# A binarised two-convolution block: the second clip moved to GpSimd in two halves, and a one-pass rounding to float16

### What is the reference?

```python
def bconv3x3(x, w): # both inputs reduced to +1 / -1, zero padding of 1
    return conv(binarize(x), binarize(w), padding=1)

x_act, x_idle = x[:, :128], x[:, 128:]
out = clip(bn1(bconv3x3(x_act, w1)) + x_act, -1, 1)
out = channel_shuffle(concat([out, x_idle + move0_bias]))
x_act2, x_idle2 = out[:, :128], out[:, 128:]
out = clip(bn2(bconv3x3(x_act2, w2)) + x_act2, -1, 1)
return channel_shuffle(concat([out, x_idle2 + move1_bias]))
```

### What does the change do?

GpSimd takes over the clip of the second result from VectorE. It does it for every image in two halves: the lower half after `sum_low`, the upper after `sum_up`; VectorE's order of these two sums is turned round accordingly. ScalarE's two rounding passes become one: it scales by `GRID / RADIX` (GRID is 2^-24) and writes float16, whose steps for such small numbers are 2^-24. The factor GRID is taken back out in `unpack`, now bfloat16, and in a gain of its own, `gain_low`. The radix goes from 2047 to 1536.

```diff
-RADIX = 2047.0
-ROUNDER = 1.5 * 2.0 ** 23
+RADIX = 1536.0
+GRID = 2.0 ** -24
...
-        rounded = [sb(f"rounded{k}", [P, HPIX], fp32) for k in (1, 2)]
-        unpack = sb("unpack", [P, P], fp16)
+        unpack = sb("unpack", [P, P], mybir.dt.bfloat16)
...
 def sum_low ...
-                                               scalar=gain[:, k:k + 1], in1=rows(tile, HROWS, HROWS),
+                                               scalar=gain_low[:, k:k + 1], in1=rows(tile, HROWS, HROWS),
...
+            link(nc.vector.tensor_scalar(gain_low, inv, 2.0 / GRID, None, ALU.mult))
...
                     if in_halves(last):
                         sum_low(1, tile, last)
-                        clip(1, rows(tile, HROWS, HROWS), (low_summed, last))
                         sum_up(1, tile, last)
-                        clip(1, rows(tile, 0, HROWS), (up_summed, last))
                         continue
+                    sum_low(1, tile, last)
                     sum_up(1, tile, last)
-                    sum_low(1, tile, last)
                 if ahead is not None:
                     take_lower(0, main[slot], 0.0, ahead)
-                if last is not None:
-                    clip(1, tile[:, :], (low_summed, last), (up_summed, last))
                 if ahead is not None:
                     pack(0, ahead)
...
-            def round_low(k, n):
-                act_engine.wait_ge(conv_ready[k], n + 1)
-                nc.scalar.activation(chunk_view(rounded[b][:, :]), bank_view(b), ACT.Copy, bias=ROUNDER,
-                                     scale=1.0 / RADIX).then_inc(rounded_ready[k], 1)
-            def narrow_low(k, n, reused):
-                act_engine.wait_ge(rounded_ready[k], n + 1)
+            def round_low(k, n, reused):
+                act_engine.wait_ge(conv_ready[k], n + 1)
                 b, users = buffers(k, n)
                 if reused:
                     act_engine.wait_ge(low_summed[b], users)
                     act_engine.wait_ge(up_ready[b], users)
-                nc.scalar.activation(low_conv[b][:, :], rounded[b][:, :], ACT.Copy, bias=-ROUNDER,
-                                     scale=1.0).then_inc(low_ready[k], 1)
+                nc.scalar.activation(chunk_view(low_conv[b][:, :]), bank_view(b), ACT.Copy, bias=0.0,
+                                     scale=GRID / RADIX).then_inc(low_ready[k], 1)
...
-                        act_engine.wait_ge(clipped[1], ended(last, part))
+                        if part == 0:
+                            act_engine.wait_ge(clipped_low, last + 1)
+                        if part == len(parts) - 1:
+                            act_engine.wait_ge(clipped[1], last + 1)
...
         def _(pool):
-            ... fill=-RADIX
+            ... fill=-RADIX / GRID
+            def clip_half(part, summed, n):
+                pool.wait_ge(summed[1], n + 1)
+                return nc.gpsimd.tensor_scalar(part, part, high[:, 1:2], low[:, 1:2], ALU.min, ALU.max)
+
+            pool.wait_ge(s_params, 1)
+            for n in range(IMAGES):
+                tile = main[n % MAIN_SLOTS]
+                clip_half(rows(tile, HROWS, HROWS), low_summed, n).then_inc(clipped_low, 1)
+                clip_half(rows(tile, 0, HROWS), up_summed, n).then_inc(clipped[1], 1)
```

More of the change, by code:

```diff
@@ L137, in binary_block @@
         bias, gain, low, high = (t[:, 2 * k:2 * k + 2] for k in range(5, 9))
+        gain_low = t[:, 30:32]
         shift = t[:, 18:19]
@@ L167, in binary_block @@
         conv_ready = [sem(f"conv_ready{k}") for k in (1, 2)]
-        rounded_ready = [sem(f"rounded_ready{k}") for k in (1, 2)]
         low_ready = [sem(f"low_ready{k}") for k in (1, 2)]
@@ L173, in binary_block @@
         clipped = [sem(f"clipped{k}") for k in (1, 2)]
+        clipped_low = sem("clipped_low")
         moved = sem("moved")
@@ L484, in _ @@
             act_engine.wait_ge(s_params, 1)
-            def round_low(k, n):
+            def round_low(k, n, reused):
                 act_engine.wait_ge(conv_ready[k], n + 1)
-                b = buffers(k, n)[0]
-                nc.scalar.activation(chunk_view(rounded[b][:, :]), bank_view(b), ACT.Copy, bias=ROUNDER,
-                                     scale=1.0 / RADIX).then_inc(rounded_ready[k], 1)
-            def narrow_low(k, n, reused):
-                act_engine.wait_ge(rounded_ready[k], n + 1)
                 b, users = buffers(k, n)
@@ L513, in _ @@
                 if now is not None:
-                    round_low(0, now)
-                    narrow_low(0, now, reused=not isinstance(now, int) or now > 0)
+                    round_low(0, now, reused=not isinstance(now, int) or now > 0)
                 if leaving is not None:
@@ L525, in _ @@
                         if part == 1 and is_last(before):
-                            round_low(1, before)
-                            narrow_low(1, before, reused=True)
-                        act_engine.wait_ge(clipped[1], ended(last, part))
+                            round_low(1, before, reused=True)
+                        if part == 0:
+                            act_engine.wait_ge(clipped_low, last + 1)
+                        if part == len(parts) - 1:
+                            act_engine.wait_ge(clipped[1], last + 1)
                         nc.scalar.activation(done, done, ACT.Identity,
@@ L532, in _ @@
                 if before is not None and not is_last(before):
-                    round_low(1, before)
-                    narrow_low(1, before, reused=last is not None)
+                    round_low(1, before, reused=last is not None)
         @block.gpsimd
@@ L540, in _ @@
             pool.wait_ge(s_unpack0, 1)
-            nc.gpsimd.affine_select(out=unpack[:, :], in_=unpack[:, :], compare_op=ALU.not_equal, fill=-RADIX,
+            nc.gpsimd.affine_select(out=unpack[:, :], in_=unpack[:, :], compare_op=ALU.not_equal, fill=-RADIX / GRID,
                                     base=0, pattern=[[-1, P]], channel_multiplier=1).then_inc(s_unpack, 1)
```

### What does the profiler show before the change?

The page is one execution under the profiler, slowest core; times in us unless marked ns, Lnnn a source line. Parts: engine busy times, 40 slices in busy tenths (PEclk is TensorE's granted clock), DMA queues, the critical chain, the costliest instruction groups (busy, mean ns, idle before and its releaser), DMA issues. The chain is left out here.

```text
span 588.6 us, 6925 instructions
## 1 busy us (share of the span) xinstructions
PE 473.1 (80%) x2560; PEld 253.6 (43%) x2560; DVE 535.3 (91%) x418; ACT 422.7 (72%) x228; POOL 1.3 (0%) x9
## 2 busy tenths in 40 slices
PE   0668988998888987998789798798789779789681
PEld 0324544554444544554345354354445445344340
DVE  6257999999999999998999999999999899999984
ACT  1254787787877787787678767687776777877955
POOL 0000000000000000000000000000000000000000
PEclk9977999999998999899789999799999889899995
DMA  8938877999999999999999999999999999998795
GB/s 300 425 152 306 317 282 280 382 375 388 348 396 349 387 361 376 381 372 389 348 378 363 361 363 380 374 381 370 362 364 360 356 391 370 361 410 324 273 383 218
DMA packets 24280, 206.80 MB, mean 351 GB/s; under 512 B 3280, under 2 KB 3280, under 8 KB 12240
## 3 DMA queue, kind: packets, MB, share of 16 engines
q1 hardware_dynamic: 24272, 206.72, 92.3%
HBM read 103.95 MB, written 102.76 MB: 351 GB/s over the span
## 5 line engine op out<-in xcount | busy, mean ns | idle before, releaser
L436 PE MATMUL conv<-packed,signs 128*128 128x392 f16 x2304 | 436.9, 346 | 92.9 <-DVE main L325 70.9
L436 PEld LDWEIGHTS conv<-packed,signs 128*128 128x128 f16 x2304 | 228.4, 101 | 290.3 <-issue 125.5
L511 ACT ACTIVATE high<-main,t 128x3136 f32<-128x3136 f32 x32 | 93.1, 2909 | 58.0 <-DVE main L332 57.4
L530 ACT ACTIVATE main<-main,t 128x3136 f32<-128x3136 f32 (+1 forms) x34 | 93.7, 2755 | 51.3 <-DVE main L332 51.3
L490 ACT ACTIVATE rounded<-conv 128x1568 f32<-128x1568 f32 x64 | 93.8, 1465 | 48.9 <-PE conv L436 48.8
L325 DVE SCALAR_TENSOR_TENSOR main<-conv,t,main 128x1568 f32<-128x1568 f32 x64 | 118.3, 1848 | 11.4 <-PE conv L446 11.3
L332 DVE TENSOR_SCALAR main<-main,t 128x3136 f32<-128x3136 f32 (+1 forms) x66 | 122.8, 1860 | 0.3
L317 DVE SCALAR_TENSOR_TENSOR main<-low_conv,t,main 128x1568 f32<-128x1568 f16 x64 | 118.1, 1845 | 4.3 <-ACT low_conv L500 4.3
L500 ACT ACTIVATE low_conv<-rounded 128x1568 f16<-128x1568 f32 x64 | 96.7, 1511 | 2.0
L310 DVE TENSOR_TENSOR packed<-upper,lower 128x1680 f16<-128x1680 f16 x64 | 65.9, 1030 | 9.8 <-PE conv L436 9.4
L446 PE MATMUL conv<-low_conv,unpack 128*128 128x392 f16 x256 | 55.6, 341 | 12.9 <-ACT low_conv L500 12.9
(11 more groups left out here) (32 smaller groups left out, 5.6 us busy)
## 6 DMA issues: line engine op xcount, KB each, us to landing
main<-x SPq DMA_DIRECT2D x32, 1568.0 KB, 9.6
out<-main SPq DMA_DIRECT2D x30, 1568.0 KB, 14.9
pass<-x SPq DMA_DIRECT2D x32, 784.0 KB, 10.8
main<-x SPq DMA_DIRECT2D x32, 784.0 KB, 10.2
out<-high SPq DMA_DIRECT2D x32, 784.0 KB, 11.8
out<-pass SPq DMA_DIRECT2D x32, 784.0 KB, 15.5
out<-main SPq DMA_DIRECT2D x4, 784.0 KB, 3.3
main<-w SPq DMA_DIRECT2D x2, 576.0 KB, 7.3
```

What stands on the lines that cost most here:

```text
L436: ins = nc.tensor.matmul(conv[b][:, chunk * BANK:chunk * BANK + CHUNK], signs[k][:, tap * P:(tap + 1) * P], window[:, :, 0:SIDE], start=(t ...
L511: nc.scalar.activation(high_tile[slot][:, :], main[main_slot(it, c - 1)[0]][:, :], ACT.Identity, bias=high_add).then_inc(moved, 1)
L530: nc.scalar.activation(done, done, ACT.Identity, bias=clip_bias[:, 1:2]).then_inc(out_final, 1)
```

### How fast was the old version?

| | before |
|---|---|
| time, median of 3 | 593.15 us (588.77 to 596.88) |
| profiled execution: time, span | 590.39 us, 588.6 us |
| VectorE (DVE) busy | 535.3 us, 91% |
| TensorE (PE) busy | 473.1 us, 80% |
| ScalarE (ACT) busy | 422.7 us, 72% |
| GpSimd (POOL) busy | 1.3 us |
| DMA, share of 16 engines' span | 92.3%, 206.72 MB |
| mean granted TensorE clock | 0.938 |

### What was predicted before the run?

VectorE and the DMA engines bound the steady part. Of 61 us taken off VectorE little can show: 13 us net if GpSimd blocks, about 20 us under the DMA cap otherwise; likeliest 8 us, so 585 us, range 571 to 606.

### Faster or slower?

The edit cost 0.53% of the run time.

The changed kernel took 593.14 us (median of 20 runs, 589.42 to 597.11) against 589.88 us for the kernel before (20 runs, 585.57 to 596.88). The ratio is 1.0053, 95% interval 1.0028 to 1.0078: half a per cent slower, though VectorE lost one clip per image and ScalarE one pass of two. The profiled execution took 591.68 us with a span of 589.6 us. Times are medians of all executions, while ratios and intervals leave out those more than 1.5% above the fastest of the same kernel, so that a ratio can differ a little from that of two medians.

The account below looks back on a forecast made before the run.

Parts of the forecast that it names:

- the way to a slower kernel that the prediction named: Each GpSimd clip takes 3 us and blocks VectorE throughout: 42 us, 635 us; slower by over 2% given 0.18.
- VectorE's wait for the four matmuls: Way from convolution to sum: VectorE waits 1.5 us in 200 for it, and ScalarE's saving shortens it.
- ScalarE's pass: ScalarE is not the limit; its saving shortens the way from convolution to sum and the kernel's end by about 1.5 us.
- The estimate of 1.5 us for a half: GpSimd's half clip, estimated from two small selects; the first can run beside the 1.85 us sum from PSUM.
- The prediction's net saving of 0.4 us an image: VectorE's net gain if GpSimd's second half clip holds it up for its length; 13 us in all.
- The cap by the loads: Steady part at 0.98 of the DMA engines' time: DMA caps the gain at about 20 us if GpSimd doesn't block.
- the floor of 572 us: 206.8 MB at 375 GB/s are 551 us, plus some 20 us for the ends, where the DMA is partly idle.

### Why the forecast of a gain was wrong

The forecast was 585 us, a gain of 8 us on the 593.15 us known then (the median of three runs). Over 20 runs of each, the kernel before took 589.88 us and the changed one 593.14 us: a small loss, 1.0053 of the time before (1.0028 to 1.0078). The range of 571 to 606 us covers the time, but that is luck: the way to a slower kernel that the prediction named was GpSimd's clips blocking VectorE throughout, and that is not what cost. Point by point:

**The main cause: the order of two sums.** The change put `sum_low` of the second result ahead of its `sum_up`. `sum_up` is what frees TensorE: from its end, 16 matmuls of the convolution and four correcting ones (`unpack`) must run before VectorE's next `sum_up`, the one of the first result. This round trip took 3.75 us with TensorE at full clock and 5.08 us where it started at half. Before, VectorE filled it with 5.35 us of other work; afterwards it has 2.0 us, stretched to 3.3 us by GpSimd, and waits for the rest. The time for one image is then this round trip plus the rest of VectorE's work, 16.52 us or about 17.9 us, whatever is done inside the round trip: the same two values came with the clip on GpSimd, with the clip on VectorE, and with GpSimd clipping only 8 of 1568 columns. With the clip on VectorE and GpSimd idle, turning the sums round moved the ratio from 0.989 to 1.0075; with the clip on GpSimd, putting them back moved it from 1.0053 to 0.9909. That is some 8 to 11 us either way.

**The step that failed.** The prediction went by VectorE's load: work taken off an engine that is busy throughout gives time back, less what GpSimd's hold on VectorE and the DMA keep. It said that every TensorE wait on VectorE follows from VectorE's order, and then never asked what the new order does to the wait in the other direction. It took VectorE's wait for the four matmuls from the kernel before, 1.5 us between 200 and 400 us, as something that could only shrink. In the changed kernel it was 12.1 us there, and 43.1 us for 11.3 us over the span; the turned sums aren't in its sum at all. The row to read was there: TensorE waited 70.9 us for `sum_up` in the page before, the largest wait between two engines in it.

**ScalarE's pass was worth more than said.** It was put at about 1.5 us at the end. With the one-pass rounding alone the kernel took 0.989 of the time before (0.980 to 0.998, 4 runs). While the pipeline fills, VectorE stands waiting, and the pass is on the way from convolution to sum: its first three such waits fell from 9.8 to 4.9 us. In the steady part it was worth nothing, as said: 16.36 us for an image in both, as long as no load holds it.

**GpSimd's clip.** The estimate of 1.5 us for a half was near: 1.64 us beside the sum from PSUM, as the prediction had it. The second half, beside VectorE's work on SBUF operands, took 2.33 us and stretched `pack`, VectorE's `tensor_tensor` that builds TensorE's input, from 1.03 to 2.31 us. The Trainium skill ("SBUF — State Buffer", "Who interferes with whom") says that a VectorE instruction with two SBUF inputs contends with a GpSimd instruction that reads SBUF; the trace agrees, as `pack` has two and grows by 1.28 us, while the sum from PSUM stays at 1.85 us. In the changed kernel this cannot be seen in the time, since the stretch lies inside a wait: with GpSimd clipping 8 of 1568 columns, `pack` lost 36 us, the wait won 36 us, and the ratio was no better, 1.0105 (1.0022 to 1.0189). The prediction's net saving of 0.4 us an image is what the kernel with the old order shows while no load holds it, 16.36 to 15.99 us, but not the 13 us that it added up to. That lasted for seven images, and over the run the clip on GpSimd brought nothing that can be measured: 0.9909 (0.9865 to 0.9954) with it, 0.989 without, both with the one-pass rounding and the old order.

**The cap by the loads held.** Undisturbed, an image took 14.76 us (nearly no clip), 15.99 us (clip on GpSimd) and 16.36 us (clip on VectorE) in the kernels with the old order of the sums, and yet all ran at 17.1 to 17.3 us an image from the 9th to the 27th, where VectorE waited for loads. No execution came below the floor of 572 us; the fastest, with nearly no clip, took 572.55 us. The loads also hid most of the harm: the changed kernel's quick and slow steps average 17.05 us, about the same pace, so it fell behind early. With only the order put back the kernel was 8.5 us ahead at the 9th image (20th `sum_up` of both results at 193.5 for 201.9 us) and 11.8 us at the last `sum_up`, one execution each.

**What stays open.** The clip on GpSimd with the old rounding and the old order took 1.0039 of the time before (1.0015 to 1.0063), where it had been expected to be about equal. Its trace shows a cost that the one-pass rounding mostly hides: ScalarE waits for GpSimd's clip before it rounds the next image, and TensorE then waited 62.6 us for the rounded result over the span, for 12.9 us before. Much of that only replaces waits for VectorE's `sum_up`, and no run shows what it costs. And what makes TensorE's clock fall in one step and not in the next, after the same 2.7 us of idling, was not tried.

### What carries over to other kernels?

An engine that is about 90% busy can still owe its pace to a round trip, as VectorE did at 87 and 91% in the kernels with the sums turned round. Before work is moved off it, list what it does between the instruction that frees a partner and the one that waits for that partner's answer; work there is free up to the length of the partner's way, and taking it out, or moving it ahead of the freeing instruction, gains nothing or costs. Put the instruction that frees the other engine as early as the data allow, and count passes on a third engine where the pipeline fills, even if that engine is never the limit later.

### What did the runs show of the hardware?

- GpSimd clips 128x1568 float32 with two operations in 1.64 us when undisturbed; 8 columns take 0.34 us. Side by side with VectorE's operations on SBUF operands the full half takes up to 2.42 us, and the 8 columns up to 1.15 us. `pack`, with two SBUF inputs, is held up by the clip (2.31 for 1.03 us); `take_lower`, with one, keeps its 1.00 us and holds up the clip that starts beside it (1.03 for 0.34 us, 8 columns).
- After 2.7 us idle, TensorE went on either at 2.4 GHz or at 1.2 GHz (granted clock 1.00 and 0.50). 16 matmuls of 392 columns took 2.90 or 4.23 us, and the slow return came in every second or third step. The Trainium skill ("TensorE: Matmul & The Clock Gate", Part 1) names 1.2 and 2.4 GHz as the two states that one sees; the windows with a granted clock of 0.50 and of 1.00 agree.
- float16 results below the normal range of float16 cost nothing: the ScalarE pass took 1.46 to 1.48 us, for 1.47 us with a float32 result. The bfloat16 `unpack` against float16 data ran at the old rate: four of its matmuls took 0.82 us at full clock in both kernels.
